# Linear attention in chunks: the state's product in eight 32x32 tiles behind the weighing, values in two banks

### What does this kernel compute?

```python
qf, kf = phi(q), phi(k)                    # phi(x) = softplus(x) + 1e-6
def step(carry, inp):                      # one token after the other
    kv, z = carry
    qt, kt, vt = inp
    kv = kv + einsum('bhd,bhe->bhde', kt, vt)
    z = z + kt
    num = einsum('bhd,bhde->bhe', qt, kv)
    den = einsum('bhd,bhd->bh', qt, z) + 1e-6
    return (kv, z), num / den[..., None]
x = layernorm(x + out @ Wo.T)
x = layernorm(x + ffn(x))                  # relu(.) * 2 between its layers
```

### What does the change do?

The state's products are taken apart into eight matmuls of 32 rows and 32 columns (one for each group and pair), and stand behind the weighing. The values of group 0 go to bank att_ps0 and those of group 1 to att_ps1, there shifted by one pair (`placed`), so the weighing of chunks 1 to 3 now also waits for the residual sum of the chunk before. The kept state shrinks from 128x768 to 128x192 elements; the ones of the denominator and the rows of `wo` are shifted to match. The copy of these ones to fp32r moves from VectorE to ScalarE, in front of `split_q` in the opening.

```diff
-        blocks = sb("blocks", [P, P])
-        blocks_r = sb("blocks_r", [P, P], F32R)
+        blocks = sb("blocks", [P, G, P])
+        blocks_r = sb("blocks_r", [P, G, P], F32R)
-        kv_sb = sb("kv_sb", [P, C - 1, G, P])
+        kv_sb = sb("kv_sb", [P, C - 1, G, 2 * DH])
...
-        att_ps = [bank("att_ps0"), bank("att_ps1")]
+        att_both = ctx.enter_context(nc.psum_tensor("att_ps", [P, 2, 512], F32))
+        att_ps = [att_both[:, 0, :], att_both[:, 1, :]]
-        num_v = att_ps[1][:, 0:G * P].rearrange("p (g t) -> p g t", g=G)
+        num_v = att_both[:, :, 0:P]
...
+            def placed(g, a):
+                to = (a + g) % PAIRS
+                return slice(2 * DH * to, 2 * DH * (to + 1))
...
             def weigh(b, c):
...
                     pe.wait_ge(attn_ready.sem, attn_ready.at(b, c))
-                    weigh_state(c)
+                    pe.wait_ge(kv_ready.sem, kv_ready.at(b, 1))
+                    pe.wait_ge(ln1_sum.sem, ln1_sum.at(b, c))
                 pe.wait_ge(s_done.sem, s_done.at(b, 2 * (c + 1)))
                 for g in range(G):
                     mm = weigh_group(c, g)
+                if c > 0:
+                    mm = weigh_state(c)
                 mm.then_inc(num_full.sem, 1)
 
             def weigh_state(c):
                 for g in range(G):
-                    pe.matmul(num_v[:, g, :], kv_sb[:, c - 1, g, :], qf[:, g, c * P:(c + 1) * P],
-                              start=(g == 0), stop=False, skip_group_check=True)
+                    for a in range(PAIRS):
+                        rows = slice(2 * DH * a, 2 * DH * (a + 1))
+                        mm = pe.matmul(num_v[placed(g, a), g, :], kv_sb[rows, c - 1, g, :], qf[rows, g, c * P:(c + 1) * P],
+                                       start=False, stop=True, skip_group_check=True)
+                return mm
...
-                        mm = pe.matmul(num_v[2 * DH * a:2 * DH * (a + 1), g, :],
+                        mm = pe.matmul(num_v[placed(g, a), g, :],
                                        vpad[:, c, g * PAIRS + a, par * 2 * DH:(par + 1) * 2 * DH],
                                        s_sb[:, c % 2, a, g, par, :],
-                                       start=(c == 0 and g == 0 and par == 0), stop=(par == 1),
+                                       start=(par == 0), stop=(c == 0 and par == 1),
                                        skip_group_check=True)
...
+                for g in range(G):
+                    act.activation(blocks_r[:, g, :], blocks[:, g, :], ACT.Copy).then_inc(blocks_ready, 1)
                 split_q(0, 0)
...
-                dve.tensor_tensor(kv_sb[:].rearrange("p c g (a e) -> p (c g) a e", a=PAIRS),
-                                  ps.rearrange("p c g e -> p (c g) e").unsqueeze(2).to_broadcast([P, KV, PAIRS, 2 * DH]),
-                                  blocks[:].rearrange("p (a e) -> p a e", a=PAIRS).unsqueeze(1)
-                                  .to_broadcast([P, KV, PAIRS, 2 * DH]), ALU.mult).then_inc(kv_ready.sem, 1)
+                dve.tensor_tensor(kv_sb[:].rearrange("p c g (q e) -> p (c g) q e", q=2),
+                                  ps.rearrange("p c g (q e) -> p (c g) q e", q=2),
+                                  parity[:].unsqueeze(1).unsqueeze(3).to_broadcast([P, KV, 2, DH]),
+                                  ALU.mult).then_inc(kv_ready.sem, 1)
```

More of the change, by code:

```diff
@@ L156, in layer_kernel @@
         ffn_ps = [bank("ffn_ps0"), bank("ffn_ps1")]
-        att_ps = [bank("att_ps0"), bank("att_ps1")]
+        att_both = ctx.enter_context(nc.psum_tensor("att_ps", [P, 2, 512], F32))
+        att_ps = [att_both[:, 0, :], att_both[:, 1, :]]
         s_ps = ctx.enter_context(nc.psum_tensor("s_ps", [P, PAIRS, 512], F32))
-        proj_ps = [att_ps[0][:], att_ps[1][:], s_ps[:, 0, :], s_ps[:, 1, :]]
+        proj_ps = [att_ps[0], att_ps[1], s_ps[:, 0, :], s_ps[:, 1, :]]
         h1_ps = [ffn_ps[0][:], ffn_ps[1][:], s_ps[:, 2, :], s_ps[:, 3, :]]
@@ L428, in denominator @@
                 ps = att_bank(b, n)
-                pe.wait_ge(blocks_ready, 1)
                 pe.wait_ge(z_low_ready.sem, z_low_ready.at(b, g + 1))
-                pe.matmul(ps[:], blocks_r[:], z_high[:, g, :], start=True, stop=False)
-                pe.matmul(ps[:], blocks_r[:], z_low[:, g, :], start=False, stop=True).then_inc(att_full.sem, 1)
+                pe.matmul(ps[:], blocks_r[:, g, :], z_high[:, g, :], start=True, stop=False)
+                pe.matmul(ps[:], blocks_r[:, g, :], z_low[:, g, :], start=False, stop=True).then_inc(att_full.sem, 1)
+            def placed(g, a):
+                to = (a + g) % PAIRS
+                return slice(2 * DH * to, 2 * DH * (to + 1))
             def states(b):
@@ L588, in opening_denominator @@
                 pe.wait_ge(qz_ready.sem, qz_ready.at(0, g + 1))
-                pe.matmul(ffn_ps[g][:], blocks[:], zc[:, g, :], start=True, stop=True).then_inc(att_full.sem, 1)
+                pe.wait_ge(blocks_ready, G)
+                pe.matmul(ffn_ps[g][:], blocks_r[:, g, :].bitcast(F32), zc[:, g, :],
+                          start=True, stop=True).then_inc(att_full.sem, 1)
             def opening_scores(c, g):
@@ L608, in opening_weigh @@
                     pe.wait_ge(attn_ready.sem, attn_ready.at(0, c))
-                    weigh_state(c)
+                    pe.wait_ge(ln1_sum.sem, ln1_sum.at(0, c))
                 for g in range(G):
@@ L1006, in opening @@
                 opening_mask(1, 0, 0)
-                dve.tensor_copy(blocks_r[:], blocks[:]).then_inc(blocks_ready, 1)
                 norm1(0, 0)
@@ L1217 @@
         "wv_t": np.ascontiguousarray(np.transpose(L0_attn_Wv)),
-        "wo_t": np.ascontiguousarray(np.transpose(L0_attn_Wo)),
+        "wo_t": np.ascontiguousarray(np.transpose(L0_attn_Wo)[np.concatenate(
+            [g * P + (p - 2 * DH * g) % P for g in range(G)])]),
         "k0": np.ascontiguousarray(L0_ffn_k0),
@@ L1226 @@
                             for g in range(G)], axis=1),
-        "blocks": (p[:, None] // DH == p[None, :] // DH).astype(np.float32),
+        "blocks": np.stack([(p[:, None] // DH == (p - 2 * DH * g)[None, :] % P // DH).astype(np.float32)
+                            for g in range(G)], axis=1),
         "ident": np.eye(P, dtype=np.float32),
```

### What did one profiled run look like?

How to read it: one execution, slowest core, us unless ns; L and a number is a source line. 1 busy time by engine, 2 the same in 40 slices (tenths; PEclk the granted TensorE clock), 3 DMA queues, 4 the chain that set the end, 5 groups by cost and what they waited for, 6 DMA issues and landing times.

```text
span 1088.9 us, 25210 instructions
## 1 busy us (share of the span) xinstructions
PE 1074.5 (99%) x9750; PEld 641.8 (59%) x9750; DVE 763.3 (70%) x1342; ACT 457.7 (42%) x823; POOL 207.4 (19%) x461
## 2 busy tenths in 40 slices
PE   8799999999999999999999999999999999999998
PEld 4456556565565656656566565655656556565654
DVE  6767678586776767767676775867857687676752
ACT  5751715417153271623617145180541716326131
POOL 1511202122030210302113021120212103021011
PEclk9999999999999999999999999999999999999999
DMA  7111202112021210211113021120211202120010
GB/s 219 39 54 36 77 14 58 39 44 67 14 58 39 58 53 24 59 32 53 53 28 83 5 55 51 37 74 14 58 39 48 63 14 58 40 56 14 10 30 20
DMA packets 90656, 51.36 MB, mean 47 GB/s; under 512 B 63120, under 2 KB 82320, under 8 KB 90640
## 3 DMA queue, kind: packets, MB, share of 16 engines
q1 hardware_dynamic: 90640, 51.14, 17.4%
HBM read 28.45 MB, written 8.39 MB: 34 GB/s over the span
## 4 chain that ended last, share of the span: by engine, by line
PE 91%; issue 5%; POOL 2%; DVE 1%; ACT 1%; DMA 0%; POOLq 0%; DVEq 0%; ACTq 0%
PE ffn_ps L514 39%; PE ffn_ps L530 10%; PE att_ps L476 5%; PE att_ps L487 5%; PE ffn_ps L498 5%; PE s_ps L498 5%; PE att_ps L375 5%; PE att_ps L353 4%; PE s_ps L362 4%; PE s_ps L405 3%; PE att_ps L470 2%; PE s_ps L411 1%; PE att_ps L448 1%; PE att_ps L431 1%; PE att_ps L432 1%
## 5 line engine op out<-in xcount | busy, mean ns | idle before, releaser
L514 PE MATMUL ffn_ps<-h,w 128*128 128x512 f16 x2048 | 467.6, 379 | 0.0
L514 PEld LDWEIGHTS ffn_ps<-h,w 128*128 128x128 f16 x2048 | 193.0, 98 | 230.3 <-issue 14.8
L972 DVE SCALAR_TENSOR_TENSOR h<-ffn_ps,h 128x512 f16<-128x512 f32 x192 | 127.3, 676 | 132.6 <-ACT h L754 131.7
L754 ACT ACTIVATE h<-ffn_ps 128x512 f16<-128x512 f32 x192 | 109.9, 589 | 222.2 <-PE ffn_ps L514 221.6
L736 ACT ACTIVATE x1p<-x 128x256 f16<-128x256 f32 x64 | 26.6, 416 | 307.8 <-DVE x L957 307.8
L915 DVE TENSOR_TENSOR s_sb<-s_ps,causal 128x1024 f32<-128x1024 f32 x120 | 143.7, 1219 | 17.5 <-PE s_ps L411 17.5
L1138 POOL TENSOR_TENSOR rs<-mv,consts 128x1 f32<-128x1 f32 x64 | 12.5, 196 | 615.5 <-DVE mv L943 615.2
L921 DVE RECIPROCAL den<-den 128x256 f32<-128x256 f32 x64 | 111.7, 1745 | 7.2 <-ACT den L726 7.2
L530 PE MATMUL ffn_ps<-w,h 128*128 128x256 f16 x1024 | 114.5, 273 | 0.0
L530 PEld LDWEIGHTS ffn_ps<-w,h 128*128 128x128 f16 x1024 | 100.1, 98 | 13.8 <-DVE h L972 0.2
L927 DVE TENSOR_TENSOR attn<-att_ps,den 128x256 f32<-128x256 f32 x64 | 27.2, 425 | 73.7 <-PE att_ps L476 73.7
(11 more groups left out here) (96 smaller groups left out, 1332.8 us busy)
## 6 DMA issues: line engine op xcount, KB each, us to landing
xt_sb<-x_t_dram SPq DMA_DIRECT2D x32, 256.0 KB, 2.9
xw_sb<-x_w_dram SPq DMA_DIRECT2D x16, 512.0 KB, 4.7
x_sb<-x_dram SPq DMA_DIRECT2D x64, 128.0 KB, 2.1
out_dram<-y SPq DMA_DIRECT2D x64, 128.0 KB, 1.7
h<-k_dram SPq DMA_DIRECT2D x1, 1024.0 KB, 8.8
x1t<-x1p SPq DMA_TRANSPOSE x64, 2.6
h<-k_dram SPq DMA_DIRECT2D x1, 512.0 KB, 6.2
kt_half<-k_half SPq DMA_TRANSPOSE x30, 2.8
```

The costliest lines, as they stand in the source:

```text
L514: mm = pe.matmul(ps[:], w1[:, d, m * P:(m + 1) * P], h1[:, h, d, :], start=(d == 0 and h == 0), stop=(d == FT - 1 and h == 1))
L754: act.activation(to[:, 0, m, :], of, ACT.Relu).then_inc(high_ready.sem, 1)
L972: dve.scalar_tensor_tensor(out=to[:, 1, m, :], in0=of, scalar=0.0, in1=to[:, 0, m, :], op0=ALU.max, op1=ALU.subtract).then_inc(low_ready.s ...
```

### How long did it take before?

| | |
|---|---|
| time, median of 3 runs | 1092.39 us (1090.06 to 1092.94) |
| the profiled execution's own time | 1090.74 us |
| its span | 1088.9 us |
| PE busy (matmul) | 1074.5 us, 99% |
| PEld busy (weight load) | 641.8 us, 59% |
| DVE busy (VectorE) | 763.3 us, 70% |
| ACT busy (ScalarE) | 457.7 us, 42% |
| POOL busy (GpSimd) | 207.4 us, 19% |
| queries times state, L470, 128x128 over 128 columns | x192, 29.5 us busy |
| weighing, L476, 128x32 over 128 columns | x2048, 70.0 us busy |
| state copy kv_sb, L932, one of it, 128x768 | 0.95 us |

### What happened to the run time?

Change in run time: +1.5%.

| | before | after |
|---|---|---|
| time, median | 1091.47 us (4 runs, 1090.06 to 1092.94) | 1107.55 us (4 runs, 1106.18 to 1108.39) |
| ratio to before | | 1.0149, 95% interval 1.0137 to 1.0161 |
| the profiled execution's own time | 1090.74 us | 1108.26 us |
| its span | 1088.9 us | 1106.5 us |
| PE busy | 1074.5 us | 1077.4 us |

The kernel is 1.5% slower.

What follows compares the result with a forecast made beforehand. TensorE, busy 99% of the span, was taken to bound the loop. Terms: -8 us for the tiles, +12 for chunk 1's wait, +1 for chunks 2 and 3, +1 for the opening; +6 us, so 1098 us, between 1092 and 1104.

Steps and rivals of the forecast that it cites:

- the wait that comes with the second bank: Chunk 1's weighing waits for the previous chunk's residual sum to read bank 0: about 0.8 us, 12 us over 15 sequences.
- The gain of the small tiles: Attention chunks on TensorE: 0.54 us of wide products replaced by 0.36 us of small tiles, 0.18 us a chunk, 8 us gained.
- Chunks 2 and 3: Waits of the weighing for bank 0 in these chunks: the residual sum ends just in time, 1 us of loss allowed.
- The opening: State products now run behind the weighing instead of before a wait for GpSimd: three times 0.36 us, about 1 us lost.
- the two ways out that the prediction named: Small tiles overlap better, 0.2 us, ending at 1091 us; or those sharing output columns run serially, 0.5 us, about 1105.

### Why was the prediction wrong?

The prediction was 1098 us, between 1092 and 1104, from 1092; measured were 1107.55. It had the side right and the size wrong: it forecast 6 us of loss and 16 came, 17.6 in the two profiled spans (1106.5 and 1088.9), which the following terms make up.

**The main cause** of the measured loss is the wait that comes with the second bank: 13.4 us. The prediction said that the weighing of chunk 1 must wait about 0.8 us for VectorE to read the residual sum's bank, 12 us in all. That step held. With the reciprocal moved out of the sum's way the wait went and the kernel took 1094.72 us, and with this wait alone put into the kernel before that one took 1109.90 us (13.3 us in the wait and 3.4 in wide products that became longer behind it). In the kernel after, the wait measures 0.89 us, in each of 15 sequences. The prediction's own rows gave 0.74 us, or 11 us, and it rounded up. It let the matmuls start as soon as the sum ended; the trace has 0.24 us between the sum's end and the weighing. Against that, the weighing would have started 0.09 us later than the wide product it replaces even without a wait, because of the switch told of next, so the wait is 0.74 + 0.24 - 0.09 = 0.89 us.

**The gain of the small tiles** was the first step that failed. The prediction took 0.54 us for the four wide passes and 0.36 for the sixteen small ones, and so 0.18 us a chunk, 8 us. The small ones take 0.38, which was near. But 0.09 to 0.10 of the 0.54 was the array's switch to 32-column tiles, which the weighing behind them needs; without wide products ahead it stands ahead of the weighing instead, at the end of the `fill` matmuls. What is won is 0.07 us a chunk (2.59 + 0.54 before, 2.68 + 0.38 with the waits moved away), 3 us over 45 chunks. With the wait taken away and the opening filled, the change did no better than 1089.39 us against 1090.87. This price stood in the trace before: 28 matmuls of 0.216 us took 6.14 us ahead of a narrow weighing. About 0.11 of the 0.38 is a switch as well, since a block of 32x32 tiles behind the weighing makes one more change of shape a chunk; the row that the prediction priced them by also ended in one, so this did not put it wrong.

**Chunks 2 and 3** were allowed 1 us for waits. From the first of their twelve `fill` matmuls to the next matmul pass 0.11 to 0.12 us more than before, but 0.09 of that is the same switch, and 0.02 to 0.03 the wait, 0.8 us in all. That term held.

**The opening** was the second step that failed. The prediction said 1 us for the state's products that now run behind the wait for GpSimd, and put nothing for the clock. The opening lost 6.5 us in the profiled execution: 1.3 us is what it is still behind when the clock is kept up, by the order of the work, and the other 5.2 us came with the lower clock. TensorE, with less to do from 28 to 36 us (4.50 us busy instead of 5.93), had its granted clock fall from 1.0 to 0.5, that is from 2.4 to 1.2 GHz, from 35.9 to 39.3 us and again from 42.8 to 53.0. The keys' projection at the start of the loop took 5.87 us instead of 3.54. With unread matmuls in the opening's waits the clock stayed at 1.0 and the kernel took 1103.67 us; with the small products of the opening back ahead of the weighing it took 1104.01 us and the clock fell only from 43.3 to 50.1 us. One and the same kernel shows the clock's price too: with the reciprocal moved, executions at a mean clock of 0.991 to 0.993 took 1093.90 to 1095.12 us, and two at 0.997 took 1090.42 and 1090.84. The kernel before is not free of it: in the experiments its executions at 1.0 took 1090.12 to 1090.87 us and those at 0.995 took 1093.43 to 1094.83. The Trainium skill, in "TensorE: Matmul & The Clock Gate", Part 1, describes such a gate with two levels that follows how busy TensorE has been; the trace agrees, with 0.5 and 1.0.

The sum is then 13.4 + 0.8 for the waits, -3.1 for the tiles and +6.5 for the opening, 17.6 us. Of the two ways out that the prediction named, neither came about: the tiles did not take as little as 0.2 us, and those that share output columns did not run one after the other, for the passes of all eight tiles start within 0.05 us. The page's busy share of 99% gave no hint of either miss.

Left open is whether the wait can be had away by placing the data otherwise, instead of by VectorE's order. Putting the output projection into the other half of bank 0 would leave both engines on one bank, and was not tried. The Trainium skill, in "PSUM — Partial Sum Buffer", PSUM bank collisions raise a hardware error, says that two engines may not touch one bank in the same 32 partitions at once, whichever bytes they use; no run here shows it.

### What carries over to other kernels?

Price a matmul that you take out by the gap to what follows it with and without it: if its neighbour runs on another array shape, the 0.10 us of the switch stays behind, and a third shape put between two others adds a switch of its own. When an output moves to another PSUM bank, look for who reads that bank last and what stands ahead of that read on its engine; here one reciprocal, 1.74 us long and not urgent, made the 13.4 us of wait and could be moved. And where TensorE already waits a lot, as in an opening, taking work off it, or putting the work behind the wait, can cost the clock: here 1.4 us less busy time in 8 us was followed by 5 us lost at the lower level.

### What did the runs show of the hardware?

- Each change of the array's shape measured here shows a gap. From the whole array to 128x32 tiles it is 0.09 to 0.10 us (12 matmuls of 512 columns: 2.59 us ahead of a wide one, 2.68 ahead of the weighing). From 128x32 to 32x32 tiles it is 0.12 us (0.23 us from start to start instead of 0.11), and about as much from 32x32 to 32x64. The weighing takes 1.01 us whether 32x32 tiles, 32x64 tiles or wide matmuls follow, because each of these is another shape. A change of type at one shape, f16 to f32 at 128x128, shows no gap.
- Eight 32x32 tiles in two banks, 16 passes over 128 columns, take 0.38 us, about 0.11 of it the switch behind them. Tiles that share output columns do overlap when they write to different banks.
- How long after VectorE's end a waiting matmul starts depends on its shape and on what was ahead: 0.24 us for the narrow weighing behind wide matmuls (564.47 to 564.71, the same in 15 sequences), 0.15 us for the wide product put behind the same wait (560.59 to 560.74).
- The granted clock can fall with small changes of the work: over the executions on record the kernel before had a mean of 0.995 to 1.0, the kernel after 0.993 to 0.996, and the ones with the filled waits 0.999 to 1.0.
